# Two-layer graph network on one core: chunk sums issued one chunk later, and the final join spread over more blocks

## What was changed

In the loop of layer 0, PE issues the sums of chunk c-1 behind the picks of chunk c (those of the eighth chunk behind the loop over chunks), and ScalarE copies and stores the sums of chunk c-1 in chunk c. In the final join the per-block work is split in more pieces and each engine's iteration b takes another block for each piece; `sq` gets two buffers.

```diff
 (PE, loop of layer 0)
+                        def summing(c):
+                            ... the waits and the matmuls into sums_ps, as before
                             last.then_inc(picked, 1)
-                            if f is not None:
-                                ... the same waits and matmuls, for chunk c
+                            if f is not None and c:
+                                summing(c - 1)
                             for u in join_steps(per, c):
                             ...
                             others(c)
+                        if f is not None:
+                            summing(BC - 1)
 (ScalarE, loop of layer 0)
                             if c:
                                 middle(c - 1)
-                            if f is not None:
-                                ... the copy of sums_ps and the store, for chunk c
+                            if f is not None and c:
+                                keep_sums(c - 1)
                         middle(BC - 1)
+                        if f is not None:
+                            keep_sums(BC - 1)
 (final join)
-            sq = sb(fold, "sq2", [NP, LO, F])
+            sq = sb(fold, "sq2", [NP, 2, LO, F])
 (final join, PE: own_part is split in turned, the transposes, and own_part, the product)
-                for b in range(len(blocks)):
-                    combine(b)
-                    if b >= 2:
-                        own_part(b - 2)
-                own_part(len(blocks) - 2)
-                own_part(len(blocks) - 1)
+                for b in range(B + 3):
+                    if b < B:
+                        combine(b)
+                    if 0 <= b - 2 < B:
+                        turned(b - 2)
+                    if 0 <= b - 3 < B:
+                        own_part(b - 3)
 (final join, ScalarE: deviation is split in square and deviation, the root)
-                for b in range(len(blocks)):
-                    if b >= 2:
-                        own_copy(b - 2)
-                    deviation(b)
-                    if b >= 3:
-                        keep(b - 3)
-                ... the last blocks
+                for b in range(B + 4):
+                    if b < B:
+                        square(b)
+                    if 0 <= b - 1 < B:
+                        deviation(b - 1)
+                    if 0 <= b - 2 < B:
+                        own_copy(b - 2)
+                    if 0 <= b - 4 < B:
+                        keep(b - 4)
 (final join, VectorE: new_h is split in variance and new_h)
-                for b in range(B):
-                    new_x(b)
-                    if b >= 1:
-                        new_h(b - 1)
-                    if b >= 3:
-                        add_own(b - 3)
-                ... the last blocks
+                for b in range(B + 4):
+                    if b < B:
+                        new_x(b)
+                    if 0 <= b - 1 < B:
+                        variance(b - 1)
+                    if 0 <= b - 4 < B:
+                        add_own(b - 4)
+                    if 0 <= b - 1 < B:
+                        new_h(b - 1)
```

More of the change, by code:

```diff
@@ L699, in _ @@
                         fi = fold_i + r * n_j + j
+                        def summing(c):
+                            s, q = divmod(c, CH)
+                            m = each[f]
+                            pe.wait_ge(low_ready, fi * BC + c + 1)
+                            pe.wait_ge(sums_ready, fi * BC + c + 1)
+                            SK = SKS[f]
+                            for x in range(m):
+                                for t in range(SK):
+                                    for a in range(PARTS):
+                                        last = nc.tensor.matmul(sums_ps[:, c % 2, x * FW:(x + 1) * FW], low_oh[:, c % 2, x * SK + t, :],
+                                                                feed[:, s, (q * m + x) * SK + t, a * FW:(a + 1) * FW],
+                                                                start=(x == 0 and t == 0 and a == 0),
+                                                                stop=(t == SK - 1 and a == PARTS - 1), skip_group_check=True)
+                            last.then_inc(summed, 1)
                         for c in range(BC):
@@ L770, in _, with keep_sums @@
                         fi = fold_i + r * n_j + j
+                        def keep_sums(c):
+                            m = each[f]
+                            act.wait_ge(sums_out[c % 4], (fi * 2 + c // 4) * 16 + 16)
+                            act.wait_ge(summed, fi * BC + c + 1 + 2 + HALF_B)
+                            nc.scalar.activation(sums_sb[:, c % 4, 0:m, :].rearrange("p k f -> p (k f)"), sums_ps[:, c % 2, 0:m * FW],
+                                                 ACT.Copy).then_inc(sums_ready, 1)
+                            act.wait_ge(sums_ready, fi * BC + c + 1 + 2)
+                            act.dma_start(sums_tab[bass.ds(((j + in_f) * BC + c) * m + first_ch[f], m), :].rearrange("k (p f) -> p k f", f=FW),
+                                          sums_sb[:, c % 4, 0:m, :]).then_inc(sums_out[c % 4], 16)
                         def middle(c):
@@ L1060, in combine, with turned @@
                     last.then_inc(combined, 1)
-                def own_part(b):
+                def turned(b):
                     lo, n = blocks[b]
@@ L1070, in own_part @@
                     last.then_inc(self_t, 1)
+                def own_part(b):
+                    lo, n = blocks[b]
                     pe.wait_ge(self_c, b + 1)
@@ L1079, in _ @@
                 pe.wait_ge(of_ready, 1)
-                for b in range(len(blocks)):
-                    combine(b)
-                    if b >= 2:
-                        own_part(b - 2)
-                own_part(len(blocks) - 2)
-                own_part(len(blocks) - 1)
+                B = len(blocks)
+                for b in range(B + 3):
[5 more added lines that the diff above has]
+                        own_part(b - 3)
             @block.scalar
@@ L1098, in _, with square @@
                                   sums2_sb[:, n % 4]).then_inc(out2[n % 4], 16)
+                def square(b):
+                    lo, n = blocks[b]
+                    act.wait_ge(centered2, b + 1)
+                    if b >= 2:
+                        act.wait_ge(var_ready2, b - 1)
+                    nc.scalar.activation(sq[:, b % 2, 0:n, :], xc[:, b % 2, 0:n, :], ACT.Square).then_inc(squared2, 1)
                 def deviation(b):
                     lo, n = blocks[b]
-                    act.wait_ge(centered2, b + 1)
-                    nc.scalar.activation(sq[:, 0:n, :], xc[:, b % 2, 0:n, :], ACT.Square).then_inc(squared2, 1)
                     act.wait_ge(var_ready2, b + 1)
@@ L1156, in new_x, with variance @@
                     center(dve, x_n, mean[:, b % 2, 0:n], xc[:, b % 2, 0:n, :], centered2)
+                def variance(b):
+                    lo, n = blocks[b]
+                    dve.wait_ge(squared2, b + 1)
+                    nc.vector.tensor_reduce(mean[:, b % 2, 0:n], sq[:, b % 2, 0:n, :], axis=AX, op=ALU.add).then_inc(var_ready2, 1)
                 def new_h(b):
                     lo, n = blocks[b]
-                    dve.wait_ge(squared2, b + 1)
-                    nc.vector.tensor_reduce(mean[:, b % 2, 0:n], sq[:, 0:n, :], axis=AX, op=ALU.add).then_inc(var_ready2, 1)
                     dve.wait_ge(std_ready2, b + 1)
@@ L1173, in _ @@
                 B = len(blocks)
-                for b in range(B):
-                    new_x(b)
-                    if b >= 1:
-                        new_h(b - 1)
-                    if b >= 3:
-                        add_own(b - 3)
-                new_h(B - 1)
-                for b in range(B - 3, B):
-                    add_own(b)
+                for b in range(B + 4):
[6 more added lines that the diff above has]
+                    if 0 <= b - 1 < B:
+                        new_h(b - 1)
         win_out = sem("win_out")
```

## What the kernel has to compute

```python
h = relu(layernorm(x))                                   # x: 12500 x 32
x = x + segment_sum(w[:, None] * (h[dst] - h[src]), src) # 412500 edges, layer 0
h = relu(layernorm(x))
hid = silu(silu(radial @ W1 + b1) @ W2 + b2)             # per edge, 64 wide
msg = tensor_product(h[src], sh, hid @ W3 + b3)          # per edge, 32 wide
x = x + h_self(h) + segment_sum(msg, dst) / 4            # layer 1
```

## The kernel as it stood

| what | value |
|---|---|
| time, median of 3 (lowest to highest) | 8779.47 us (8774.77 to 8782.39) |
| profiled execution: its time, its span | 8736.71 us, 8734.9 us |
| PE busy, weight loads busy | 6548.9 us (75%), 4573.1 us (52%) |
| DVE busy | 5926.0 us (68%) |
| ACT busy | 4892.2 us (56%) |
| POOL busy | 6285.2 us (72%) |
| scatters of layer 0 (L970) | 3232, mean 983 ns |
| building `low_oh` in the loop (L916) | 4544, 799.7 us busy |
| small matmuls of the sums (L732) | 13632, 438.3 us busy |
| granted clock of PE, mean | 0.774 |

### Its profile

The page is one execution under the profiler, slowest core; times in us unless marked ns, Lnnn a source line. Parts: engine busy times, 40 slices in busy tenths (PEclk is TensorE's granted clock), DMA queues, the critical chain, the costliest instruction groups (busy, mean ns, idle before and its releaser), DMA issues. The chain is left out here.

```text
span 8734.9 us, 184809 instructions
## 1 busy us (share of the span) xinstructions
PE 6548.9 (75%) x46821; PEld 4573.1 (52%) x46821; DVE 5926.0 (68%) x21603; ACT 4892.2 (56%) x20777; POOL 6285.2 (72%) x6494
## 2 busy tenths in 40 slices
PE   4666666667767777777747888888888888888887
PEld 2333333334444444444435666666666666666666
DVE  6444444456666677777766777777777777777776
ACT  3666666666666655655513555555555555555555
POOL 4777777777777776767615777777777777777776
PEclk6666666667776677777757888888888888888888
DMA  4333333335555565676552222222222222222222
GB/s 167 108 105 102 106 105 102 103 108 145 136 138 144 139 171 162 172 189 167 152 122 55 44 44 44 44 44 44 44 41 44 44 44 44 44 44 44 43 41 47
DMA packets 1051619, 803.80 MB, mean 92 GB/s; under 512 B 639961, under 2 KB 949962, under 8 KB 1047926
## 3 DMA queue, kind: packets, MB, share of 16 engines
q1 hardware_dynamic: 619904, 519.44, 23.3%
q0 software_dynamic: 209152, 149.21, 7.6%
q10 hardware_dynamic: 222442, 133.68, 5.2%
HBM read 466.74 MB, written 337.03 MB: 92 GB/s over the span
## 5 line engine op out<-in xcount | busy, mean ns | idle before, releaser
L970 POOL DMA_INDIRECT binned<-load_b,where x3232 | 3176.6, 983 | 1137.5 <-issue 1010.0
L1275 POOL DMA_INDIRECT hs<-h_tab,idx_sb x3232 | 3068.8, 950 | 1227.5 <-issue 921.3
L1319 PE MATMUL paths_ps<-w_sb,hid_sb 65*128 65x256 f32 x6472 | 1778.5, 423 | 609.1 <-DVE parts L1409 587.1
L1329 PE MATMUL acc_ps<-parts,onehot 128*128 128x248 f32 x6464 | 1795.8, 430 | 65.9 <-DVE parts L1409 65.5
L1319 PEld LDWEIGHTS paths_ps<-w_sb,hid_sb 65*128 65x128 f32 x6472 | 1306.6, 208 | 1015.6 <-DVE parts L1409 805.0
L1290 ACT ACTIVATE scaled<-hs,sh_sb 128x32 f32<-128x32 f32 x3232 | 773.5, 310 | 1819.2 <-DMA hs<-h_tab,idx_sb 1772.8
L1329 PEld LDWEIGHTS acc_ps<-parts,onehot 128*128 128x128 f32 x6464 | 1440.6, 224 | 313.3 <-DVE parts L1409 92.9
L677 PEld LDWEIGHTS rank_ps<-in_bin,ones_b 128*128 128x128 bf16 x2424 | 236.2, 115 | 1742.3 <-DVE in_bin L903 1214.9
L1392 DVE TENSOR_TENSOR prod<-paths_ps,scaled 128x256 f32<-128x256 f32 x2424 | 877.2, 417 | 323.9 <-ACT scaled L1290 323.7
L677 PE MATMUL rank_ps<-in_bin,ones_b 128*128 128x294 bf16 (+2 forms) x2424 | 445.8, 307 | 865.5 <-DVE in_bin L903 865.5
L1297 ACT ACTIVATE dist<-iota_row,delta 128x128 f32<-128x128 f32 x3232 | 1019.9, 386 | 0.0
(11 more groups left out here) (192 smaller groups left out, 9310.6 us busy)
## 6 DMA issues: line engine op xcount, KB each, us to landing
hid_sb<-hidden SPq DMA_DIRECT2D x406, 256.0 KB
dig_sb<-digits SPq DMA_DIRECT2D x202, 512.0 KB
hidden<-hid ACTq DMA_DIRECT2D x202, 512.0 KB
feed<-binned SPq DMA_DIRECT2D x56, 1200.0 KB
binned<-load_b,where POOLq DMA_INDIRECT x3232
hs<-h_tab,idx_sb POOLq DMA_INDIRECT x3232, 2.3
feed<-binned SPq DMA_DIRECT2D x58, 800.0 KB
binned<-zeros SPq DMA_DIRECT2D x43, 800.0 KB
```

Source lines behind the costliest of these rows:

```text
L970: pool.indirect_dma_start(binned, bass.IndirectOffsetOnAxis(ap=where[:, c, t:t + 1], axis=0), load_b[:, c, t, :], None).then_inc(sent[c], 16)
L1275: pool.indirect_dma_start(hs[:, s, t, :], None, h2_tab, bass.IndirectOffsetOnAxis(ap=idx_sb[:, s, t:t + 1], axis=0)).then_inc(got[c], 16)
L1319: last = nc.tensor.matmul(paths_ps[:, c % 2, t, :], hid_sb[:, s, e:e + P], w3_sb[:], start=True, stop=True)
L1329: last = nc.tensor.matmul(acc_ps[:, s, 0:RC], onehot[:, c % 2, t, :], parts[:, c % 2, t, :], start=(q == 0 and t == 0), stop=(q == CH - 1 ...
```

## Forecast, written ahead of the run

It took GpSimd's 1.286 us a scatter as the loop's floor and PE's 6.3 us a block as the final join's pace. From 8779 us it took 58 us (loop) and 28 us (join): 8693 us, range 8655 to 8750 us.

## On the chip

Change in run time: -0.88%.

| what | value |
|---|---|
| time after, median of 4 (lowest to highest) | 8698.66 us (8693.20 to 8706.61) |
| time before beside it, median of 4 | 8777.12 us (8770.42 to 8782.39) |
| ratio, 95% interval | 0.9912 (0.9895 to 0.9929), 78.5 us less |
| a later set of runs: after, median of 5; before, median of 9 | 8671.21 us; 8735.66 us |
| ratio, 95% interval | 0.9924 (0.9910 to 0.9937), 64.5 us less |

The kernel before took 8777.12, 8747.07 and 8735.66 us in three sets of runs. Each kernel is compared only with the set it ran beside. The execution of before that was traced took 8736.71 us.

What follows compares the result with a forecast made beforehand.

Steps and rivals of the forecast that it cites:

- 58 us for the loop of layer 0: Loop of layer 0, third to fifth spans: 60% of 96 us of scatter time above 1.286 us each would be saved.
- 28 us for the final join: Final join: eight of eleven blocks each save 4.0 us, 32 us, less 4 us for the longer drain.
- The floor of the loop: Loop of layer 0: GpSimd needs at least 1.286 us a scatter, as in the first span, which sums nothing.
- the 96 us: Loop of layer 0: 32 us over the third span's 448 scatters plus 64 us over the 480 of fourth and fifth.
- The step that failed in the loop: Third to fifth spans: shortening the mutual waits of VectorE and PE would recover 60% of 96 us, 58 us.
- the ring between VectorE and PE: Loop of layer 0: PE waits 30.3 us for one-hots, VectorE 23.4 us for ranks, in 200 us; the first wait goes.
- nearly full: Third to fifth spans: VectorE is almost always busy and keeps its own gaps, so only 60% of 96 us counts.
- The step that failed in the join: Final join: PE, no longer idling 4.06 us a block, runs through its 6.3 us, above VectorE's roughly 5.5 us.
- The rival: Last three spans: sums and join delay ranks 0.3 us in each of 232 chunks, costing 70 us: 8821 us; slower 0.03.

## Looking back

### Why the prediction was right as a whole, and wrong in both of its terms

The prediction was 8693 us, 86 us less than 8779 us. The change took 78.5 us off in one set of runs (ratio 0.9912) and 64.5 us in another (0.9924). The direction and the range were right. Its two terms were 58 us for the loop of layer 0 and 28 us for the final join. The chip gives the opposite weights: the loop change alone takes 24.5 us off (ratio 0.9972, 0.9962 to 0.9981) and the join change alone 40.0 us (0.9958, 0.9944 to 0.9972).

**The main cause** of the gain is the new order of PE in the final join. With that alone, and the other engines in their old order, the kernel took 38.9 us less (ratio 0.9954, 0.9938 to 0.9969), beside a full change that took 64.5 us off in the same set of runs. The loop change gives the smaller part, 24.5 us by itself. In the old order PE's step b held the transposes of block b-2 and then their product, which waits for ScalarE's copy. ScalarE, in order, first had to take the root of block b-1, whose sum VectorE makes only behind the new x of block b. So in every block PE stood for about 4 us until VectorE was through, and VectorE then stood for about 5 us until PE had combined the next. Three steps behind, the product finds its copy ready.

**The floor of the loop**, 1.286 us a scatter as in the first span, held. The forecast counted 96 us above it over the last three spans, from two stretches; the whole spans, 928 scatters in 1302 us, lay 109 us above it. With the load of the bins issued first as well, the pace reached 1.30 us, and these spans took 1207 us.

**The step that failed in the loop** is that 60% of the 96 us would come from the ring between VectorE and PE, two engines that wait for each other in turn. The loop change alone gave 24.5 us. The ring did get shorter, as forecast: in the first traces of before and after VectorE waited 54 us less for ranks in these spans. But it waited 58 us more for the load of the bins, from which it builds the one-hots, and the spans took 1302.1 and 1303.6 us. With the loop change alone it was 32 us less and 14 us more than in the old loop, and 17 us gained. That load goes out on SyncE's queue behind seven others, 8.6 us behind the first of them in one half step, which is itself held back until the messages of an earlier half step are done; VectorE had run up to it. The wait was there before, 50 us in those spans, and the forecast left it out. With the load moved to the front, the kernel before gains 54.6 us, and the full change takes 138.8 us off. The forecast also said that the change puts the sums where PE would otherwise wait for VectorE: PE's wait for the one-hots, 179.7 us in these spans, went, but one of 189.7 us for VectorE's reading of the ranks came in its place, and fell to 77.9 us only with the load in front. And VectorE was not nearly full: it was busy 77% of the time in the forecast's stretch of the third span, and 83% with the load in front. The page "Perfetto Trace Analysis" of the Trainium skill, section "Optimization Strategy", says to find the gaps of the engine in question and what blocks it in each; the trace agrees, if all of them are listed: the load's wait was a small one on that list, and it grew when the first shrank.

**The step that failed in the join** is that PE, no longer waiting, would still need its 6.3 us a block, and so set the pace above VectorE's 5.5 us. The 6.3 us was PE's time at a low clock. In the steady part before, the granted clock was 0.70 (a mix of 1.2 and 2.4 GHz) with PE busy 28.4 of 50 us; after, it was 1.00 (2.4 GHz), with waits of about 1 us a block. The eight combining matmuls take 2.82 us in place of 4.62 us and the product 0.82 us in place of 1.60 us. PE's whole work of a block is then 3.5 us (25.82 us of 35, times 4.69), below VectorE's, and VectorE at 94% busy sets 4.69 us, less than the 5.5 us it was put at. A block went from 10.33 to 4.69 us, 5.6 us less and not 4.0. From the join's first load to layer 1's first load the eleven blocks took 112.9 us before and 68.6 us with the join's new order, 44 us less, not 28. The page "TensorE: Matmul & The Clock Gate" of the Trainium skill, "Loop structure matters more than you think", says that the loop nest decides whether matmuls stay at the fast clock; the two granted clocks, 0.70 and 1.00, agree.

**The rival**, that sums and in-loop join back to back would hold up the ranks by 0.3 us a chunk, did not come: VectorE's wait for ranks fell.

The two misses have opposite signs, 34 us too much in the loop and 12 us too little in the join, so it was luck that the sum came out nearer than its parts. What stays open is why the full loop change gives so unevenly: with the old loop and the late load the last three spans took 1302.1, 1305.4 and 1304.4 us in three traces, and with the later sums 1303.6, 1288.1 and 1280.2 us. The wait for the load is longest in the longest of these (108.5 us against 80.7 and 79.2 us), but what moved it was not tried, and the three come from three sets of runs.

### What to carry to other kernels

Before crediting a shorter ring with its whole wait, list the other waits of the engine that sets the pace, down to the small ones, and ask when each of their sources is issued: a load that is a little late now can cost more once its consumer speeds up. Where a step waits for another engine's answer to something the same step sent, put the answer's use one step later; here that one edit on PE alone gave nearly all of the join's gain. And when a change closes PE's gaps, price its remaining work at the faster clock, and look for the engine that is second.

### What the runs showed of the hardware that was not expected

- PE's busy time in the final join shrank with its gaps: over the whole join 63.80 us busy before (clock 0.69) and 46.96 us after (0.84), for the same matmuls.
- A DMA issued right behind the large load can hold its queue. With the load first and the full change, issuing `dig_sb` took SyncE 7.86 us at 3796.57 us and at most 8.63 us in the loop, with a median of 0.34 us; in the kernel before it never took more than 0.39 us. The kernel was faster all the same.
- The order in which one queue issues its loads, and with it the waits that a load stands behind, was worth 54.6 us of 8747 us in the kernel before, with the same transfers.
